# First two stages of a graph layer in turns of eight row tiles, with four units of x ahead of the adjacency's end, and the last block turned tile by tile

## The diff under test

The number of units whose x is loaded ahead of the adjacency's end goes from six to four; the other four of the first quarter are loaded behind it, have their statistics from the last step on, and are normalised in slots 7, 9, 12 and 14 (before: two, in slots 5 and 6). The first two stages no longer run one after the other: both take their first eight row tiles (which need four units), then both take the other eight, so the first stage ends at slot 24 and the second at slot 32; the work on finished tiles follows these ends. The two units whose low halves GpSimd makes are now 2 and 3. The last block of the adjacency is turned so that each row tile of its second half is finished by itself, and VectorE adds the first two without waiting for the rest. The degree chain has one operation fewer, the first piece's high half is shared by ScalarE and VectorE, the last multiplication with W starts on the high half, the reload of a form begins one stage later, and the idle matmuls are one fewer in each place. The diff, cut:

```diff
-IDLE_TURNS = (12, 7)
+IDLE_TURNS = (11, 6)
+STAT_BEHIND = (99, 1)
+G_AT = (0, 1)
+TURNS = [(0, 8), (8, 16)]
-POOL_UNITS = (4, 6)
-EARLY = 6
-LATE_H = (5, 6)
+POOL_UNITS = (2, 4)
+EARLY = 4
+LATE_H = (7, 9, 12, 14)
-EARLY_LO = {4: [4, 5]}
-DSV_AT = (9, 12)
-H_EARLY = [-8, -7, -6, -6, -5, -5]
+EARLY_LO = {2: [2, 3]}
+DSV_AT = (26, 29)
+H_EARLY = [-8, -7, -6, -6]
...
-    x_step = [0, 0, 0, 0, 1, 1]
-    stat_slot = [-10, -10, -10, -10, -9, -9, -1, 0]
+    x_step = [0, 0, 0, 0]
+    stat_slot = [-10, -10, -10, -10, -1, 0, 1, 2]
     h_slot = H_EARLY + list(LATE_H)
-    h_slot += [16, 19, 22, 25, 28, 31, 34, 38]
+    h_slot += [19, 21, 24, 26, 29, 31, 34, 38]
...
+    stage_rows = [(g, i) for i0, i1 in TURNS for g in range(2) for i in range(i0, i1)]
+    stage_rows += [(tau // T, tau % T) for tau in range(2 * T, SLOTS)]
+
+    def tiles_at(tau, at):
+
+        ends = [2 * T - (TURNS[-1][1] - TURNS[-1][0])] + [T * (s + 1) for s in range(1, PLAIN - 1)]
+        return [PAIR * s + at.index(tau - end) for s, end in enumerate(ends) if tau - end in at]
...
-        row_tiles = list(range(UNITS, UNITS + EARLY)) + list(range(EARLY)) + [m for m in range(T) if m % UNITS >= EARLY]
+        row_tiles = [8, 9, 10, 11, 0, 1, 2, 3, 12, 13, 4, 5, 6, 7, 14, 15]
+        piece_at = {(row_tiles[i], g): t for t, (g, i) in enumerate(stage_rows[:STEPS])}
...
-            sp.wait_ge(acc_done, PLAIN_TILES - PAIR)
+            sp.wait_ge(acc_done, PLAIN_TILES)
             reload_form(1)
-            sp.wait_ge(acc_done, PLAIN_TILES)
             reload_form(0)
...
-                    nc.scalar.activation(l_hi(t), s_piece(t), ACT.Copy, scale=dneg[:, mt:mt + 1]).then_inc(l_hi_ready, 1)
+
+                    cols = slice(0, WIDE // 2 if t == 0 else WIDE)
+                    nc.scalar.activation(l_hi(t)[:, cols], s_piece(t)[:, cols], ACT.Copy,
+                                         scale=dneg[:, mt:mt + 1]).then_inc(l_hi_ready, 1)
...
-                    if s < len(steps) - 1 or k:
-                        relu_s(s, k)
+                    relu_s(s, k)
                     for p in mirrors_at[s]:
                         if k not in DVE_MIRRORS[pairs.index(p)]:
                             take_mirror(p, k)
-                    if s == len(steps) - 1 and k == 0:
-
-                        relu_s(s, k)
...
-                dve.wait_ge(a_turned, GRP * s + (k + 1 if i < j else GRP))
+
+                alone = i < j or s == len(steps) - 1 and k < GRP // 2
+                dve.wait_ge(a_turned, GRP * s + (k + 1 if alone else GRP))
...
+            def split_first_hi():
+
+                mt = piece_of(0)[0]
+                nc.vector.tensor_scalar(l_hi(0)[:, WIDE // 2:WIDE], s_piece(0)[:, WIDE // 2:WIDE], dneg[:, mt:mt + 1], None,
+                                        ALU.mult).then_inc(first_hi_ready, 1)
...
-            nc.vector.tensor_tensor(t, dsafe[:], y, ALU.mult).then_inc(deg_chain, 1)
+
+            nc.vector.scalar_tensor_tensor(t, y, -0.5, y, ALU.mult, ALU.mult).then_inc(deg_chain, 1)
...
-            nc.vector.tensor_tensor(t, t, y, ALU.mult).then_inc(deg_chain, 1)
+            nc.vector.tensor_tensor(t, t, dsafe[:], ALU.mult).then_inc(deg_chain, 1)
...
-            nc.vector.tensor_scalar(t, t, -0.5, 1.5, ALU.mult, ALU.add).then_inc(deg_chain, 1)
...
-            nc.vector.tensor_tensor(y, y, t, ALU.mult).then_inc(deg_chain, 1)
-            dve.wait_ge(deg_chain, 10)
+            nc.vector.scalar_tensor_tensor(y, t, 1.5, y, ALU.add, ALU.mult).then_inc(deg_chain, 1)
+            dve.wait_ge(deg_chain, 9)
             nc.vector.tensor_scalar(dneg[:], y, scale, -2.0 ** (L_EXP - 64), ALU.mult, ALU.mult).then_inc(d_ready, 1)
+            dve.wait_ge(d_ready, 1)
+            split_first_hi()
...
-                    for u in stat_at.get(tau, []):
-                        statistics(u)
                     for t in range(LEAD):
                         split_l_lo(t)
+                        if t in STAT_BEHIND:
+                            statistics(EARLY + STAT_BEHIND.index(t))
...
-                for q in range(GRP):
-                    if q == GRP // 2:
+                for half in range(2):
+                    if half:
                         pe.wait_ge(adj_half, 16)
                     for k in range(GRP):
-                        if q == 0:
+                        if half == 0:
                             pe.wait_ge(a_added, GRP * (s - 1) + k + 1)
                         n = GRP * j + k
-                        last = nc.tensor.transpose(ps[:, k, q * P:(q + 1) * P], S[:, GRP * i + q, n * P:(n + 1) * P], ident[:])
-                        if q == GRP - 1:
+                        for q in range(half * GRP // 2, (half + 1) * GRP // 2):
+                            last = nc.tensor.transpose(ps[:, k, q * P:(q + 1) * P], S[:, GRP * i + q, n * P:(n + 1) * P],
+                                                       ident[:])
+                        if half:
                             last.then_inc(a_turned, 1)
...
-            for s in range(PLAIN):
-                for i in range(T):
-                    products(s, i)
-                    if s and i in W_AT:
-                        multiply_w(PAIR * (s - 1) + W_AT.index(i))
+            for tau in range(SLOTS):
+                products(*stage_rows[tau])
+                for e in tiles_at(tau, W_AT):
+                    multiply_w(e)
...
-                pe.wait_ge(g_lo_ready, TILES + h)
+                pe.wait_ge(g_hi_ready, TILES + h)
...
+                    if i == 0:
+                        pe.wait_ge(g_lo_ready, TILES + h)
```

More of the change, by code:

```diff
@@ L198, in xn_bank @@
             return T_BANK if u % 2 and h_slot[u] < form_slot[0] else XN_BANK
-        row_tiles = list(range(UNITS, UNITS + EARLY)) + list(range(EARLY)) + [m for m in range(T) if m % UNITS >= EARLY]
+        row_tiles = [8, 9, 10, 11, 0, 1, 2, 3, 12, 13, 4, 5, 6, 7, 14, 15]
+        piece_at = {(row_tiles[i], g): t for t, (g, i) in enumerate(stage_rows[:STEPS])}
         def piece_of(t):
             if t < STEPS:
-                return row_tiles[t % T], t // T
+                return row_tiles[stage_rows[t][1]], stage_rows[t][0]
             if t >= T3_FROM:
@@ L310, in gnn_layer @@
         l_hi_ready = sem("l_hi_ready")
+        first_hi_ready = sem("first_hi_ready")
         l_lo_ready = sem("l_lo_ready")
@@ L508, in _ @@
                         reload_x(k)
-                if tau >= T and tau % T in STORE_AT:
-                    result(PAIR * (tau // T - 1) + STORE_AT.index(tau % T))
+                for e in tiles_at(tau, STORE_AT):
+                    result(e)
                 for i in range(HALF):
@@ L624, in _ @@
                     normalise(pair_slot[tau - LN_STEP] * LN_BATCH)
-                s = tau // T
-                if s and tau % T in ADD_AT:
-                    add_x(PAIR * (s - 1) + ADD_AT.index(tau % T))
+                for e in tiles_at(tau, ADD_AT):
+                    add_x(e)
             scale_rows(2)
@@ L740, in _ @@
             for tau in range(SLOTS):
-                s = tau // T
-                if s and tau % T < PAIR:
-                    split_g_hi(PAIR * (s - 1) + tau % T)
+                for e in tiles_at(tau, G_AT):
+                    split_g_hi(e)
                 if tau + LEAD < STEPS:
@@ L785, in _, with statistics @@
         def _(dve):
[L786 to L791, removed]
+            def statistics(u, b0=0, b1=GRP):
+                if b0 == 0:
+                    wait_x(dve, u)
+                    if u >= LN_SLOTS:
+                        dve.wait_ge(ln_v_ready, (u - LN_SLOTS) // LN_BATCH + 1)
+                for b in range(b0, b1):
                     last = nc.vector.bn_stats(stats[:, u % LN_SLOTS, b, :], x_buf(u, b, b + 1))
-                last.then_inc(stats_ready, 1)
+                if b1 == GRP:
+                    last.then_inc(stats_ready, 1)
             def split_h_lo(u):
@@ L816, in take_diag @@
                 nc.vector.scalar_tensor_tensor(d, ident[:], dminus[:, mt:mt + 1], d, ALU.mult, ALU.add).then_inc(s_diag, 1)
+            def split_first_hi():
+                mt = piece_of(0)[0]
+                nc.vector.tensor_scalar(l_hi(0)[:, WIDE // 2:WIDE], s_piece(0)[:, WIDE // 2:WIDE], dneg[:, mt:mt + 1], None,
+                                        ALU.mult).then_inc(first_hi_ready, 1)
             def split_l_lo(t):
                 dve.wait_ge(l_hi_ready, t + 1)
+                if t == 0:
+                    dve.wait_ge(first_hi_ready, 1)
                 if t >= T3_FROM:
@@ L1024, in _ @@
                                     ALU.bitwise_and).then_inc(deg_chain, 1)
-            dve.wait_ge(deg_chain, 6)
-            nc.vector.tensor_scalar(t, t, -0.5, 1.5, ALU.mult, ALU.add).then_inc(deg_chain, 1)
             dve.wait_ge(deg_chain, 7)
             nc.vector.reciprocal(scale, unscale).then_inc(deg_chain, 1)
-            dve.wait_ge(deg_chain, 8)
-            nc.vector.tensor_tensor(y, y, t, ALU.mult).then_inc(deg_chain, 1)
```

(24 more changed lines are left out.)

## The computation

```python
h = jnp.maximum(_layernorm(x, axis=-1), 0.0)
HW = jnp.einsum('bnf,fo->bno', h, W)
A_norm = jax.nn.relu((adj + adj.T) * 0.5)
D = jnp.sum(A_norm, axis=1)
D_safe = jnp.where(D > 0, D, 1.0)
d = jnp.where(D > 0, D_safe ** (-0.5), 0.0)
L_norm = jnp.eye(N) - d[:, None] * A_norm * d[None, :]
out = x + jax.nn.relu(jnp.einsum('nm,bmo->bno', L_norm, HW))
```

## The kernel as it stood

| | before |
|---|---|
| median of 3 runs | 402.4 us (402.3 to 402.48) |
| profiled execution | 402.48 us, span 400.7 us |
| TensorE (PE) busy | 375.3 us, 94% of the span |
| VectorE (DVE) busy | 312.4 us, 78% |
| ScalarE (ACT) busy | 189.9 us, 47% |
| GpSimd (POOL) busy | 120.2 us, 30% |
| first matmul of the plain stages | 63.24 us into the span |

### One profiled run, no edit

One profiled execution on the slowest core, in us unless ns is written; L12 is line 12 of the kernel. 1 busy time (PEld: TensorE's weight loads), 2 busy tenths in 40 slices (PEclk: granted clock), 3 DMA queues, 4 the chain that ended last, 5 costly groups with the idle time before them and its releaser, 6 DMA issues.

```text
span 400.7 us, 6165 instructions
## 1 busy us (share of the span) xinstructions
PE 375.3 (94%) x2146; PEld 201.3 (50%) x2146; DVE 312.4 (78%) x606; ACT 189.9 (47%) x408; POOL 120.2 (30%) x260
## 2 busy tenths in 40 slices
PE   3478888999999999999999999999999999999995
PEld 3378763445444444545454445444544544454454
DVE  2886889887999887999859579967965796679246
ACT  1475986879977777777754134212211221113001
POOL 0499406397698235654411120400000000000000
PEclk9998999999999999999999999999999999999999
DMA  8999999001147222341344039921130122012203
GB/s 257 370 387 386 388 301 253 26 27 55 53 144 224 106 81 71 115 157 54 105 159 132 26 112 345 306 79 54 52 106 2 52 74 85 2 52 80 79 27 106
DMA packets 69567, 55.00 MB, mean 137 GB/s; under 512 B 2848, under 2 KB 58272, under 8 KB 69536
## 3 DMA queue, kind: packets, MB, share of 16 engines
q1 hardware_dynamic: 69536, 54.60, 42.8%
HBM read 39.91 MB, written 14.68 MB: 136 GB/s over the span
## 4 chain that ended last, share of the span: by engine, by line
PE 85%; DVE 7%; DMA 2%; SPq 2%; issue 2%; ACT 0%; DVEq 0%
PE ps L1215 14%; PE ps L1216 14%; PE ps L1221 14%; PE ps L1231 11%; PE ps L1233 10%; PE ps L1232 10%; PE ps L1134 3%; DMA S<-in_adj_dram 2%; PE ps L1169 2%; DVE S L805 2%; SPq L434 2%; PE ps L1267 2%; PE ps L1269 2%; PE ps L1268 2%; DVE S L881 1%
## 5 line engine op out<-in xcount | busy, mean ns | idle before, releaser
L1216 PE MATMUL ps<-S,hbuf 128*128 128x512 f16 x240 | 91.0, 379 | 0.0
L1215 PE MATMUL ps<-S,hbuf 128*128 128x512 f16 x240 | 91.0, 379 | 0.0
L1221 PE MATMUL ps<-S,hbuf 128*128 128x512 f16 x256 | 76.2, 379 | 0.0
L1231 PE MATMUL ps<-S,hbuf 128*128 128x512 f16 x152 | 57.6, 379 | 0.0
L1233 PE MATMUL ps<-S,hbuf 128*128 128x512 f16 x152 | 57.6, 379 | 0.0
L1232 PE MATMUL ps<-S,hbuf 128*128 128x512 f16 x152 | 57.6, 379 | 0.0
L720 ACT ACTIVATE g<-ps 128x512 f16<-128x512 f32 x31 | 18.2, 595 | 68.1 <-DVE ps L904 32.0
L662 ACT ACTIVATE ps<-hbuf,lnt 128x128 f32<-128x128 f32 x104 | 41.7, 448 | 5.0 <-DVE hbuf L797 5.0
L824 DVE SCALAR_TENSOR_TENSOR S<-S,dneg 128x512 f16<-128x512 f32 x54 | 40.7, 768 | 3.7 <-ACT S L681 3.4
L681 ACT ACTIVATE S<-S,dneg 128x512 f16<-128x512 f32 x54 | 37.9, 717 | 6.0 <-DVE S L824 5.8
L1221 PEld LDWEIGHTS ps<-S,hbuf 128*128 128x128 f16 x256 | 25.0, 98 | 30.3 <-DVE S L824 0.3
(11 more groups left out here) (143 smaller groups left out, 697.9 us busy)
## 6 DMA issues: line engine op xcount, KB each, us to landing
S<-in_adj_dram SPq DMA_DIRECT2D x15, 1024.0 KB, 14.1
hbuf<-in_x_dram SPq DMA_DIRECT2D x64, 128.0 KB, 3.5
sums<-in_x_dram SPq DMA_DIRECT2D x32, 256.0 KB, 2.8
out_dram<-sums SPq DMA_DIRECT2D x31, 256.0 KB, 2.3
t_forms<-work SPq DMA_DIRECT2D x24, 256.0 KB, 2.8
S<-t_forms SPq DMA_DIRECT2D x5, 1024.0 KB, 9.7
S<-in_adj_dram SPq DMA_DIRECT2D x2, 512.0 KB, 12.3
S<-t_forms SPq DMA_DIRECT2D x1, 768.0 KB, 9.7
```

The source lines that it names most:

```text
L1215: nc.tensor.matmul(acc, hbuf[:, u, 0, at:at + P], l_hi(t), start=(i == 0), stop=False)
L1216: nc.tensor.matmul(acc, hbuf[:, u, 1, at:at + P], l_hi(t), start=False, stop=False)
L1221: last = nc.tensor.matmul(acc, hbuf[:, u, 0, at:at + P], l_lo(t), start=False, stop=(i == T - 1))
L1231: nc.tensor.matmul(acc, a_hi, b_hi, start=starts, stop=False)
```

## Expected

TensorE is busy almost without a gap from its first product, so its start and the splits keeping up bound the kernel, with loads binding before. Gains of 2.5 us less 0.4 us of stalls gave 400.3 us, range 398.9 to 401.9.

## Timing with the edit

The kernel needs nearly the same time, 0.27% less.

The changed kernel takes 401.45 us (401.32 to 401.66) against 402.51 us of the kernel before: a ratio of 0.9973, 95% interval 0.9965 to 0.9982. That is 1.06 us faster, inside the range but half of the 2.1 us that were forecast. The profiled execution took 401.33 us, its span 399.5 us.

The account below looks back on a forecast made before the run.

Parts of the forecast that it names:

- The load: Ahead of the first product: two units of x, 0.52 MB at 386 GB/s, leave the queue, bringing later blocks forward 1.35 us.
- The last block: Last adjacency block: VectorE starts about 1.0 us sooner tile by tile, ScalarE's six passes remain behind the first mirror; 0.6 us counted.
- The degree chain and the first piece: Before the first product: one small operation fewer, 0.1 us; half the first piece takes ScalarE about 0.35 us less.
- The end: At the kernel's end, two of the last matmuls go ahead of the low half: 0.1 us gained.
- The stalls: First 32 slots: two more units normalised behind the start, mostly absorbed by pieces running six slots ahead; 0.4 us lost.
- The other side: First turns: VectorE has no room, TensorE waits for low halves by all 3.2 us, 403.1 us; slower given 0.08.

## Afterwards

### Why the gain was half of the forecast

**The main cause.** Moving the work on two units behind the start of the products gained 1.88 us at the start and lost 1.94 us to stalls of TensorE at slots 21 and 31 (a slot is one row tile's six matmuls, 1.30 us). The larger one, 1.57 us at slot 21, is a wait for the low half of the last of the four units behind the start, unit 7, which VectorE ended at 88.86 us, when the slot was due at 87.43. With six units ahead again and the rest of the change kept, the stalls are gone, the first product comes at 62.11 instead of 60.23 us, and the kernel takes 401.26 us, as long as the whole change within the intervals (0.9966, 0.9953 to 0.9979, against 0.9973, 0.9965 to 0.9982). So the part that gives the change its name was worth nothing, and the gain of 1.06 us (1.35 us in the run without that part) belongs to its side parts: the last block, the shared first piece and the end. The side parts were not run one by one; their shares below are read from the trace.

**The load, forecast 1.35 us, was 1.87 us.** The forecast took 0.52 MB at 386 GB/s. In the kernel before, the four transfers of the two units are issued between the first blocks (from 7.10 to 10.72 us), and from 10 to 20 us the queue moves 370 GB/s, after the change 387. The 17 GB/s over 10 us are 0.17 MB, 0.44 us more, which is most of the difference. Why these transfers cost more than their bytes stays open.

**The last block, forecast 0.6 us, was about 0.9 us.** VectorE's additions start 2.84 us earlier, the sum of the degrees 2.78 us (57.53 instead of 60.31), of which 1.87 is the load. The forecast took 1.0 us for the turns and let ScalarE's passes behind the first mirror take back 0.4; they took back less, and the 1.0 us was nearly all kept.

**The degree chain and the first piece, forecast 0.45 us, were 0.23 us.** The sum of the degrees starts 2.78 us earlier and the degree factor 2.80 us earlier, so that one operation less brought 0.02 us: the path went through the maximum of the degrees, not through it. Sharing the first piece brought 0.21 us: ScalarE's half took 0.52 us where the whole had taken 0.73. The end brought about 0.1 us, as forecast.

**The stalls, forecast 0.4 us, were 1.94 us: here the prediction failed.** Its sum ahead of the first product was 2.4 us and came out at 3.01; without this term the change would have gained more than forecast. Two steps of its argument were wrong. First, that the six slots by which the pieces run ahead of TensorE, 7.8 us, would absorb most of the extra work: the six is an order in the program, not a stock. At the first product one piece is ready, and every piece of lead has to be earned by splitting faster than 1.30 us a slot, in the very slots into which the work was moved. The price was about right (two units take ScalarE 4.3 us, forecast 4.8), the room was not: measured from the first product, the two units delay unit 7's low half by 4.0 us (28.63 us after it, 24.64 with six units ahead), and TensorE could take 2.4 us of that without waiting. Second, the forecast looked for room on one engine in one stretch, the 4.87 of 5 us of VectorE from 80 to 85 us. Over 28 us neither engine is full (24.25 us on VectorE, 22.75 on ScalarE), but they are not full at the same time: up to 72 us VectorE is (12.85 of 13), from 73 us ScalarE is (14.52 of 15), and a piece needs both, with ScalarE at most two pieces ahead, so the slacks don't add up.

Three runs bear that out. With 1.54 us taken from ScalarE in the second regime (half of the normalisation of units 6 and 7 left out) the stall at slot 21 fell by 0.76 us: unit 6's part came out in full (VectorE's wait for ScalarE ahead of it fell from 1.61 to 0.84 us), unit 7's brought nothing, since VectorE is without a gap behind that wait. With 1.05 us of VectorE's work (four diagonal corrections) moved out of the first regime, ScalarE's as it was, it fell by 0.66 us, of which slot 31 took 0.27 back. With 3.1 us of VectorE's work (the next quarter's statistics) moved out of the second regime it fell only by 0.23 us, VectorE then waiting 1.34 us for ScalarE: the way through VectorE's statistics and the way through ScalarE are there almost equally long. That last run also upset my own reading of the chain of waits, which leads through those statistics: where two engines hand work to each other, the chain shows one way through, and not how much room the other way had.

The Trainium skill's page "Perfetto Trace Analysis", section "Optimization Strategy", says that a kernel can have several regimes whose most-contended engine changes, and that interleaving them can help. The trace agrees as to the regimes, 12.85 of 13 us on one engine and then 14.52 of 15 on the other; that a better interleaving would win the rest back is shown only for 0.39 us over both slots, with the four diagonal corrections moved later.

**The other side.** The rival was that VectorE has no room in the first turns and TensorE waits for low halves by all of 3.2 us, 403.1 us. Its kind came, not its size: the stalls were 1.94 us, VectorE was full up to 72 us, and the wait at slot 21 ended with a low half that VectorE made; but ScalarE's full stretch lies on that way too, which the rival left out. What stays open is the share of each moved operation in the 1.94 us, since the two units were only put back together, and whether an order alone would have helped: unit 7's high half was there at 86.75 us, and VectorE took it up at 88.18, behind statistics and a piece. No run puts it first.

### What to carry to other kernels

Work moved from ahead of a start to behind it is free only if the engines that feed the critical one have room there together, in the same microseconds; compare the moved time with the room of each regime, not with an average or one stretch. A lead written into the program's order is zero at the start. When a start comes earlier and the end hardly does, look for the first slot whose pitch differs: two rows, 87.00 and 89.87, told where 1.57 of 1.95 us had gone. Then look at what that slot needs, by the program: the view named a pass that ended after the wait was over.

### What the runs showed of the hardware

- A wait of TensorE of 1.41 us left its granted clock alone (matmuls stayed at a pitch of 0.22 us behind it); a wait of 3.23 us, in the run with the next quarter's statistics moved later, was followed by a stretch at a granted clock of 0.50, the lower of the two levels, with a pitch of 0.43 us and slots of 2.56 and 2.14 us instead of 1.30.
- Four small passes cost ScalarE far more than one large: four of 128 columns took 1.60 us, one pass of 512 columns 0.60 us. The small ones read a scale and a bias for each partition, the large one none, so the size is not the only difference. The Trainium skill's page "ScalarE: Activation LUTs", section "What ACT_TABLE_LOAD costs", gives a fixed part per pass that grows with each per-partition operand; the trace agrees (0.45 us for a pass of 128 columns with two such operands).
